# Weight scales from sums of magnitudes on ScalarE, an early last tile, and one branch on TensorE

### What does this kernel compute?

```python
def fake_quant(x, scale, zp):
    q = jnp.clip(jnp.round(x / scale + zp), 0.0, 255.0)
    return (q - zp) * scale
...
x = x + fake_quant(_layernorm(x), s1, z1) @ fake_quant(ctx_4096, s2, z2)   # x: (2, 1024, 2048), ctx: (2, 2048, 2048)
...
# the FFN, on the layer norm of the new x: rows of 2048, weight (2048, 2048), 64 centroids
dots = softmax(h @ centroids.T / 0.1)
hits = dots > 0.01
dense = h @ weight.T + bias
out = where(hits.any(axis=1)[:, None] & hits.any(axis=0)[assignments][None, :], dense, 0)
return x + out
```

### What was edited?

Three things are changed. From the third dense weight tile on, and for all pairs, the scale comes from the sum of magnitudes of a partition's row, which ScalarE makes with one pass of Abs and an accumulator (two passes of 2048 for a pair), in place of VectorE's maximum; GpSimd's maximum over partitions stays, for pairs over two columns, which VectorE joins. For the very last output tile ScalarE scales and biases the sum without its last product, VectorE multiplies it by the mask and adds it to the residual, and after the last product VectorE adds that product, scaled and masked, in two operations. On TensorE the branch on `fraction` is taken once around the peeled transposes and both batches, in place of once for each batch after the transposes.

```diff
@@ GpSimd
-                    pool.wait_ge(pmax_ready, w + 1)
-                    pool.partition_all_reduce(pair_w[w % 2][:, 1:2], pair_w[w % 2][:, 0:1], P,
+                    pool.wait_ge(pmax_ready, 2 * w + 2)
+                    pool.partition_all_reduce(pair_w[w % 2][:, 1:3], pair_w[w % 2][:, 6:8], P,
                                               bass.bass_isa.ReduceOp.max).then_inc(pall_ready, 1)
@@ ScalarE
+            def bound_w(o, s):
+
+                act.wait_ge(w_in[s], 16 * (o // 2 + 1))
+                wait(act, wmax_ready, o - 2)
+                act.activation(xu8[:, :], w_f[s], ACT.Abs, accum_out=wst[:, s, 0:1]).then_inc(wmax_ready, 1)
+
             highs1(0)
             with act.Fori(1, NT // 4) as i:
                 highs1(i)
+            bound_w(2, 0)
             exp(1)
...
+            bound_w(3, 1)
             mask_tile(1, 0)
             high_w(3, 1)
...
             for o in range(2, OP - 2):
                 for g in range(GA):
                     mask_and_unit(o, g)
+                    if g == 1:
+                        bound_w(o + 2, o % 2)
                 high_w(o + 2, o % 2)
+
+            def bound_pair(w):
+
+                if w >= NW:
+                    return
+                for blk in range(4):
+                    act.wait_ge(raw_in[blk], 16 * (w + 1))
+                raw = raw_w.rearrange("p s m -> p (s m)")
+                act.wait_ge(wmax_ready, OP - 2)
+                for h in range(2):
+                    wait(act, pmax_ready, 2 * w + h)
+                    act.activation(xu8[:, :], raw[:, h * D:(h + 1) * D], ACT.Abs,
+                                   accum_out=pair_w[w % 2][:, 6 + h:7 + h]).then_inc(pmax_ready, 1)
...
             for half in range(2):
+                if half == 1:
+                    bound_pair(0)
...
             for w in range(NW):
+                bound_pair(w + 1)
                 act.wait_ge(product_ready, products_of(w, 0))
...
-                mask_sum(w, 3)
-                part_high(w + 1, 6)
+                if w < NW - 1:
+                    mask_sum(w, 3)
+                    part_high(w + 1, 6)
+                else:
+                    n = NTILES - 1
+                    o = PIECES[n][1]
+                    act.wait_ge(sum_ready, NP * w + 5)
+                    act.wait_ge(final_step, n - 1)
+                    act.activation(t_out[n % 2], s2_sb, ACT.Identity, scale=pair_osc[w % 2][:, o % 2:o % 2 + 1],
+                                   bias=rsel[:, 1, o:o + 1]).then_inc(masked_ready, 1)
@@ VectorE: max_w(2, 0), max_w(3, 1), max_w(o + 2, o % 2), pair_max(0) and pair_max(w + 1) are taken out
-                dve.tensor_scalar(big, big, 2.0 ** -100, None, ALU.max).then_inc(pscale_step, 1)
+                dve.scalar_tensor_tensor(out=big, in0=big, scalar=2.0 ** -100, in1=pair_w[w % 2][:, 2:3],
+                                         op0=ALU.max, op1=ALU.max).then_inc(pscale_step, 1)
...
-                add_product(w, 6, 6, s2_sb, t[3], m + 3)
-                part_low(w + 1, 6)
-                finish(m + 3)
-                pair_out_scale(w + 1)
+                if w < NW - 1:
+                    add_product(w, 6, 6, s2_sb, t[3], m + 3)
+                    part_low(w + 1, 6)
+                    finish(m + 3)
+                    pair_out_scale(w + 1)
+
+
+            n = NTILES - 1
+            b, o, c = PIECES[n]
+            u, t, q = out_sb[n % 2], t_out[n % 2], q_bc[:, b * MB + c * G:b * MB + (c + 1) * G]
+            dve.wait_ge(masked_ready, n + 1)
+            dve.tensor_tensor(t, t, q, ALU.mult).then_inc(last_step, 1)
+            dve.wait_ge(*y_in_at(n))
+            dve.wait_ge(last_step, 1)
+            dve.tensor_tensor(u, u, t, ALU.add).then_inc(last_step, 1)
+            dve.wait_ge(product_ready, products_of(NW - 1, 6))
+            dve.wait_ge(last_step, 2)
+            dve.scalar_tensor_tensor(out=t, in0=product_bank(NW - 1, 6), scalar=pair_osc[(NW - 1) % 2][:, o % 2:o % 2 + 1],
+                                     in1=q, op0=ALU.mult, op1=ALU.mult).then_inc(last_step, 1)
+            dve.wait_ge(last_step, 3)
+            dve.tensor_tensor(u, u, t, ALU.add).then_inc(final_step, 1)
@@ TensorE
-            pe.wait_ge(consts, 5)
-            for t in range(PEEL):
-                transposes(t, t % 2, t % 4)
-
             def batch0(frac):
 
+                pe.wait_ge(consts, 5)
+                for t in range(PEEL):
+                    transposes(t, t % 2, t % 4)
                 for n in range(PEEL):
...
-            either(batch0)
-            either(batch1)
+            def both(frac):
+                batch0(frac)
+                batch1(frac)
+
+            either(both)
```

More of the change, by code:

```diff
@@ L261, in bass_xattn_ffn @@
             "diag_ready qb_ready qbc_ready member_step picked_ready").split()]
-        waited = sem("waited")
+        waited, last_step = sem("waited"), sem("last_step")
         stored_w, y_in_w = [[sem(f"{k}{n}") for n in range(2)] for k in ("stored_w", "y_in_w")]
@@ L1218, in max_w @@
                 dve.wait_ge(w_in[s], 16 * (o // 2 + 1))
[L1219 to L1222, removed]
+                dve.tensor_reduce(wst[:, s, 0:1], w_f[s], AX.X, ALU.max, apply_absolute_value=True).then_inc(peak_step, 1)
+                peak_diagonal(s)
             def low_w(o, s):
@@ L1329, in _ @@
             low(1, NT - 1, 3)
-            max_w(2, 0)
             shift_logits(1)
@@ L1403, in _ @@
             out_scale(1, 1)
-            max_w(3, 1)
             finish(GA)
@@ L1412, in _ @@
                 out_scale(o, o % 2)
-                max_w(o + 2, o % 2)
                 for g in range(GA):
@@ L1417, in _ @@
                 low_w(o + 2, o % 2)
[L1419 to L1427, removed]
             def pair_scale(w):
@@ L1448, in mix_weights @@
                     return
-                dve.wait_ge(pmax_ready, w + 1)
+                dve.wait_ge(pmax_ready, 2 * w + 2)
                 dve.tensor_tensor(S3, A11, A21, ALU.subtract).then_inc(mixed_ready, 1)
@@ L1479, in _ @@
                 finish_and_mix(*TILES[n])
-            pair_max(0)
             finish(N0 + 4)
@@ L1505, in _ @@
                 t = [t_out[(m + r) % 2] for r in range(4)]
-                pair_max(w + 1)
                 dve.wait_ge(s1_ready, w + 1)
```

### Where does the old version spend its time?

One profiled execution on the slowest core, in us unless ns is written; L12 is line 12 of the kernel. 1 busy time (PEld: TensorE's weight loads), 2 busy tenths in 40 slices (PEclk: granted clock), 3 DMA queues, 4 the chain that ended last, 5 costly groups with the idle time before them and its releaser, 6 DMA issues.

```text
span 956.6 us, 12915 instructions
## 1 busy us (share of the span) xinstructions
PE 900.2 (94%) x4746; PEld 423.3 (44%) x4746; DVE 742.7 (78%) x1099; ACT 393.7 (41%) x403; POOL 178.0 (19%) x157
## 2 busy tenths in 40 slices
PE   0589999999999989999999999999999999999995
PEld 0234444444455446544444444444444444444442
DVE  7987665987898999879988986563987876978832
ACT  2556757897854544323233232112323323313311
POOL 0014233574234740000000000000011111111011
PEclk9989999999999989999999999999999999999998
DMA  7887988899889300054444443586237399824111
GB/s 292 318 312 269 322 293 274 327 324 299 272 267 387 137 1 1 19 184 173 186 167 187 143 154 132 207 318 224 96 108 246 107 296 299 266 100 170 40 66 55
DMA packets 73018, 192.19 MB, mean 201 GB/s; under 512 B 8192, under 2 KB 22528, under 8 KB 71936
## 3 DMA queue, kind: packets, MB, share of 16 engines
q1 hardware_dynamic: 68000, 175.15, 52.5%
q0 software_dynamic: 4960, 16.26, 4.9%
HBM read 132.66 MB, written 58.72 MB: 200 GB/s over the span
## 4 chain that ended last, share of the span: by engine, by line
PE 74%; DVE 17%; issue 3%; ACT 3%; DMA 1%; POOL 1%; DVEq 0%; POOLq 0%; ACTq 0%; SPq 0%
PE ps L1554 21%; PE ps L1797 10%; PE ps L1796 10%; PE ps L1795 10%; PE ps L1700 7%; PE ps L1701 7%; PE ps L1702 7%; DVE XY L1026 2%; DVE RX L1387 2%; DVE bnst L956 1%; DVE R L1226 1%; DVE wst L1219 1%; DVE RX L1390 1%; DVE RX L1037 1%; ACT R L795 1%
## 5 line engine op out<-in xcount | busy, mean ns | idle before, releaser
L1700 PE MATMUL ps<-XY,R 128*128 128x512 f16 x512 | 194.8, 381 | 2.9 <-DVE XY L1076 1.7
L1701 PE MATMUL ps<-XY,R 128*128 128x512 f16 x512 | 194.8, 380 | 0.0
L1702 PE MATMUL ps<-XY,R 128*128 128x512 f16 x512 | 194.8, 380 | 0.0
L1795 PE MATMUL ps<-XY,R 128*128 128x512 f16 x448 | 169.8, 379 | 0.0
L1796 PE MATMUL ps<-XY,R 128*128 128x512 f16 x448 | 169.8, 379 | 0.0
L1797 PE MATMUL ps<-XY,R 128*128 128x512 f16 x448 | 169.8, 379 | 0.0
L1554 PE MATMUL ps<-R,RQ 128*128 128x512 f16 x512 | 113.3, 383 | 3.5 <-DVE XY L1004 3.3
L904 ACT ACTIVATE acc<-acc,rsel,bnst 128x512 f32<-128x512 f32 x32 | 26.1, 814 | 160.7 <-DVE acc L1501 160.7
L1554 PEld LDWEIGHTS ps<-R,RQ 128*128 128x128 f16 x512 | 50.0, 99 | 66.7 <-issue 5.0
L1700 PEld LDWEIGHTS ps<-XY,R 128*128 128x128 f16 x512 | 50.4, 98 | 61.9 <-issue 2.7
L1702 PEld LDWEIGHTS ps<-XY,R 128*128 128x128 f16 x512 | 50.3, 98 | 60.9 <-issue 0.8
(11 more groups left out here) (190 smaller groups left out, 1327.3 us busy)
## 6 DMA issues: line engine op xcount, KB each, us to landing
RC<-in_ctx_t SPq DMA_DIRECT2D x64, 512.0 KB, 5.5
XY<-in_x SPq DMA_DIRECT2D x16, 1024.0 KB, 7.7
XY<-in_xT SPq DMA_DIRECT2D x32, 512.0 KB, 7.5
y_kept<-XY SPq DMA_DIRECT2D x32, 512.0 KB, 6.9
mixed_rows<-RX SPq DMA_DIRECT2D x16, 1024.0 KB, 4.1
RX<-in_w_t SPq DMA_DIRECT2D x32, 512.0 KB, 5.5
RQ<-y_kept SPq DMA_DIRECT2D x34, 256.0 KB, 2.7
halves_kept<-XY SPq DMA_DIRECT2D x4, 2048.0 KB, 15.4
```

The costliest lines, as they stand in the source:

```text
L1700: pe.matmul(acc, w_hi[s][:, k, :], hi, start=(k == 0), stop=False)
L1701: pe.matmul(acc, w_hi[s][:, k, :], lo, start=False, stop=False)
L1702: return pe.matmul(acc, w_lo[s][:, k, :], hi, start=False, stop=(k == NK - 1))
L1795: pe.matmul(acc, p_hi[i][:, k, :], hi, start=(k == 0), stop=False)
```

### What were the times without the change?

| | before |
|---|---|
| time, median of 3 runs | 956.22 us (956.19 to 957.75) |
| profiled execution: its own time, its span | 958.37 us, 956.6 us |
| TensorE (PE) busy | 900.2 us, 94% |
| VectorE (DVE) busy | 742.7 us, 78% |
| ScalarE (ACT) busy | 393.7 us, 41% |
| VectorE's maximum over a dense weight tile (L1219, 128x2048) | 2.28 us each, 8 |
| VectorE's maximum over a weight pair (L1426, 128x4096) | 4.42 us each, 8 |
| ScalarE's split of a dense weight tile (L795, 128x2048) | 2.00 us each |
| VectorE's three-operand pass from PSUM (L1004, 128x512) | 745 ns each |

### Did it help?

Change in run time: -0.48%.

The changed kernel takes 952.02 us (median of 18 runs, 949.72 to 955.93) against 956.6 us for the kernel before, run beside it (18 runs, 953.67 to 959.04): ratio 0.9952, 95% interval 0.9941 to 0.9963, or 3.5 to 5.6 us less. The profiled execution took 951.03 us, its span is 949.2 us.

What follows compares the result with a forecast made beforehand. TensorE was taken to bound the kernel from 361 us to the last product. From 956.2 us, 1.0 for the weight wait and 1.6 for the tail left 953.6; predicted 953.5 us, range 951.6 to 956.0.

Steps and rivals of the forecast that it cites:

- the tail: After the last product: VectorE's work falls from 3.12 to 1.55 us, 1.6 us less; the residual lands just in time.
- The pair stage: Weight pairs, 600 to 941 us: TensorE always busy, so moving 4.42 us per pair off VectorE changes only slack.
- The wait for the low halves: At one dense weight tile TensorE waits 1.0 us; without VectorE's earlier maximum low halves come about 2 us sooner, closing it.
- At the head TensorE waits for data anyway: At the kernel's start, taking TensorE's branch once was counted as gaining nothing, since TensorE waits for data there.
- The boundary between the batches: TensorE's second branch falls in an idle of 0.97 us; VectorE and the loads pace what follows, so nothing was counted.
- The strongest way to the other side: First dense or pair tiles: ScalarE, waiting for raw weights, costs TensorE about 4 us, giving 957.6 us; chance of slower 0.06.

### Why was the prediction right, and where its sum was short?

The prediction forecast 2.7 us less, from 956.2 to 953.5 us; 4.6 us less were measured (3.5 to 5.6). The main cause of the 4.6 us is the dense sums, the sums of magnitudes of the dense weight tiles: with all maxima put back on VectorE, and the rest of the change kept, the kernel took 955.04 us, 0.9980 of the kernel before, against 0.9952 with the sums, which makes 2.7 us of 956.8. With only the dense sums kept it was 0.9957, with only the pair sums 0.9987. The second part is the tail, 1.64 us in the traces. What is left, 0.3 us, is less than the uncertainty. But the parts lean on each other: the 2.7 us hold with the single branch in place. With TensorE's two branches put back, the sums and the early last tile took the kernel to 0.9963, which is 3.5 us (2.3 to 4.8); less the tail's 1.64 us, about 1.9 us (0.7 to 3.1) are then the sums' own, an estimate. And the single branch, which the prediction put at nothing, is worth 1.1 us by the ratios when everything else is in place, and perhaps more (at the end of this section).

**The tail was right.** The prediction put VectorE's work behind the last product at 1.55 us instead of 3.12, and the residual's load as landing just in time. The trace has 1.48 us instead of 3.12, and the early addition ended 0.26 us before the last product was there. Between the kernel with the single branch alone (1.0005) and the one with the single branch and the early last tile (0.9980) the times give 2.4 us, with intervals that hold 1.64.

**The pair stage was right.** VectorE's maximum of 4.42 us per weight pair was said to run in TensorE's shadow. TensorE is busy for all of 600 to 935 us with the maxima and without them, and the kernel with the pair maxima put back alone is at 0.9957 against 0.9952.

**The wait for the low halves was the step that failed, by its size.** The prediction took 1.0 us for it, as the profile before showed, and closed it. The place was right: TensorE reaches the fifth weight tile and waits for VectorE's low half. But the size is a difference of two arrivals, and with the single branch in place closing it was worth 2.7 us. TensorE's own work from its first dense matmul behind the last wait of the logit stage to this tile is the same in three traces with dense maxima on VectorE: 490.86 - 352.40 - 0.98 = 137.48 us in the kernel before, 488.57 - 348.36 - 2.74 = 137.47 with the single branch added, 489.34 - 349.02 - 2.85 = 137.47 with the early last tile as well. VectorE's low half ends 138.4 us after the same start in the kernel before, and 140.2 in the other two. So TensorE waited 1.0 us in the profiled execution of before, and 2.6 to 2.8 in the three traces with a single branch and dense maxima. In the changed kernel the low half is ready 135.6 us after that start, 1.9 us ahead of TensorE. These are the start, the low half and the meeting in the kernel before, and behind them the start and the low half in the changed kernel:

```profile
352.40 0.38 PE L1700 MATMUL ps<-XY,R 128*128 128x512 f16 x1 [1.68 <-DVE XY L1076]
488.45 2.35 DVE L1226 SCALAR_TENSOR_TENSOR R<-RC,wst,R 128x2048 f16<-128x2048 f32 x1 [2.07 <-ACT R L795]
490.86 0.39 PE L1700 MATMUL ps<-XY,R 128*128 128x512 f16 x1 [0.98 <-DVE R L1226]
```

```profile
347.86 0.38 PE L1737 MATMUL ps<-XY,R 128*128 128x512 f16 x1 [1.67 <-DVE XY L1110]
481.12 2.35 DVE L1258 SCALAR_TENSOR_TENSOR R<-RC,wst,R 128x2048 f16<-128x2048 f32 x1 [2.07 <-ACT R L795]
```

What made the wait longer the traces show: in those three, VectorE stands still for 1.7 to 2.1 us near 478 us, for ScalarE's high half of a mix unit, which itself waits until the save of the unit before has landed. This is ScalarE's row in the kernel with the single branch alone, and behind it the one of the kernel before (start, duration; the idle before it and what ended it):

```profile
477.34 2.00 ACT L842 ACTIVATE RX<-RX 128x1024 f16<-128x1024 f32 x2 [7.99 <-DMA mixed_rows<-RX]
```

```profile
479.62 2.00 ACT L842 ACTIVATE RX<-RX 128x1024 f16<-128x1024 f32 x2 [6.13 <-DMA mixed_rows<-RX]
```

The save took 5.9 us from issue to landing there, and 4.0 in the kernel before. In all three traces an instruction transfer of 0.02 MB falls between the issue and the landing of this save (at 474.5 to 475.0 us with the single branch alone, where the save runs from 471.4 to 477.3). In the five other traces the save takes 4.0 us and no such transfer falls into it; in the changed kernel one comes at 472.5 to 473.0, just behind the landing at 472.3. Whether the one makes the other was not tried, nor whether the branch brings it about. VectorE's stream had no slack there with the dense maxima in it: the stall of 1.7 to 2.1 us made the low half 1.6 to 1.9 us later against the common start. The prediction said that the low halves would come about 2 us sooner. What the sums free on that path are two maxima of 2.28 us, those of the fourth and fifth weight tiles: the one of the third stood ahead of a wait for the logits, which grew from 0.67 to 2.87 us in its place. Twice VectorE now waits about 0.85 us for ScalarE's evictions there. So 4.56 - 1.69 = 2.87 us are freed, and the low half is indeed 138.4 - 135.6 = 2.8 us sooner than in the kernel before.

The prices of the exchange were as expected. ScalarE's pass over a dense tile takes 1.89 us, and the read of its accumulator 0.19:

```profile
L827 ACT ACTIVATE xu<-RC x3: 1894/1895/1896, 379.6 to 533.6; 128x2048 uint8<-128x2048 f32 x3
L827 ACT ACTIVATION_READ_ACCUMULATOR xu<-RC x3: 187/188/188, 381.4 to 535.4; 128x1 f32 x3
```

So 2.08 us of ScalarE, which after the change is busy for 59.0 of the 170 us from 430 to 600, replace 2.28 us of VectorE, which before was busy for 149.5 of them. The Trainium skill's page "VectorE: DVE Perf Modes", section "Rules for kernel authors", says of tensor_reduce on a hot path: "Expect 1× — it's the slowest DVE op. Consider restructuring". That it is the slowest the trace does not show: VectorE's maximum took 2.28 us for 2048 elements, its float32 two-operand pass 1.22 us for 1024 and the low half's pass 2.35 us for 2048. The restructuring, here onto ScalarE, is what paid.

**"At the head TensorE waits for data anyway" was wrong.** The prediction counted nothing for the head. In the kernel before, the first attention product starts at 37.10 us, yet ScalarE had placed the last rows it needs at 33.17; 3.9 us of the idle were not for data. With the branch ahead of the transposes the first product starts at 33.93, 0.05 us after the last placing. Most of that is lost again at the next wait for data: the next long idle ends at 58.57 before and at 57.67 after, 0.9 us apart, or 1.6 us counted from the first transposes, which came 0.7 us later in the trace of the changed kernel (28.68 against 27.97). Put back alone, the branches cost 1.1 us of 956.8 (0.9963 against 0.9952, intervals that overlap). As the only change, the single branch brings nothing by its median (1.0005, 0.9990 to 1.0020). In its trace TensorE waits 1.8 us longer at the fifth weight tile than before, though it still passes it 2.3 us earlier (488.57 against 490.86). So by these medians the branch paid only with the dense sums in place. The boundary between the batches was rightly counted as nothing: with both branches there, batch 1 started 0.06 us after batch 0.

The Trainium skill's page "Runtime: NRT & Kernel Launch", section "Instruction fetch mechanics", says that a taken branch whose target lies outside the fetched pages has to wait for a transfer of the target page. With one branch, put behind the transposes, the profile calls the idle of 6.03 us at the head "issue", and an instruction transfer of 0.02 MB falls into it at 33.5 to 34.0 us; both agree. In the two traces read with the branch ahead of the transposes such a transfer comes only at 36.0 us or later, behind the start of the first product. That the idle is the transfer's own time, no run here shows.

The strongest way to the other side, ScalarE blocked on raw weights so that TensorE loses 4 us, did not come: ScalarE does stand idle for 33.3 us, in eight waits for raw weights ahead of its pair passes, and TensorE, busy for all of 600 to 935 us, loses nothing by it.

What stays open: how long the kernel before waits at the fifth weight tile in the median execution. One profile has 1.0 us. The 2.7 us of the sums were measured with the single branch in place, and the estimate of 1.9 us without it (0.7 to 3.1) does not exclude the predicted 1.0 us there.

The branch's own worth is open as well, because single runs differ in their granted clock. Over all runs the clock is not what the change won: its mean is 0.991 in 18 runs of the changed kernel and 0.992 in 42 of the kernel before, between the levels of 1.2 and 2.4 GHz. But the runs with the two branches put back (8) and with the branch behind the transposes (6) all had 0.992 or more, while in every other kernel some runs had less than 0.990. Of the runs with 0.991 or more alone, the medians are:

| | runs | median |
|---|---|---|
| kernel before | 17 of 25 | 956.4 us |
| changed kernel | 12 of 18 | 951.0 us |
| two branches put back | 8 of 8 | 953.9 us |
| all maxima put back on VectorE | 6 of 12 | 954.0 us |
| single branch as the only change | 6 of 12 | 954.9 us |

So the sums keep their size, 3.0 us against 2.7, but the branch goes from 1.1 to 2.9 us with the sums in place, and from nothing to 1.5 us as the only change. With so few runs these are estimates. The granted clock also makes part of the 7.3 us between the two profiled executions: between 162 and 349 us it averages 0.96 in the kernel before and 0.99 in the changed one, and TensorE is busy for 180.6 and 177.3 us of that stretch. Nothing in the change was shown to cause that.

### What carries over to other kernels?

A short wait of the limiting engine in a profile is not the worth of taking it away: it is the distance between two arrivals in one execution, and it grows or shrinks when either side comes earlier or later. Measure each side from a common start: how long the limiting engine needs to the meeting point, how long the helper needs, and which transfers the helper can still be held by. An earlier start of the limiting engine can be lost, in whole or in part, at the next meeting that a helper sets, so clear the helper too, and expect single changes to be worth less alone than together. And before a difference of one or two microseconds is given to a change, compare runs of about the same granted clock.

### What did the runs show of the hardware?

A save of 1 MB from SBUF to HBM beside a store of 0.25 MB landed after 4.0 us in five traces and after 5.7 to 6.2 us in three others, at the same place of the program; only in those three did an instruction transfer of 0.02 MB fall between its issue and its landing. A taken branch on TensorE at the head, while the DMA engines were at 0.85 of their time, left 3.1 to 4.2 us between the last data and the first matmul in three traces; where the branch stood ahead of the transposes, 0.05 and 0.06 us were left in two. The second branch, between the batches, left 0.06 us in the one trace that shows it without a wait for data.
